# Two local-attention layers as single pieces with new orders at their seams, and the last centring as a product

## What was changed

- Both layers are written as one piece per engine, with explicit orders, in place of one block per layer with common step functions.
- At the end of attention (`turn`) each engine has its own order: the norms of chunks 0 and 1 use banks 0 and 1 and stand among the last three tiles, and the first hidden products stand among the last tile's work. GpSimd, not ScalarE, copies the shifted tokens of these two chunks. Later norms use bank 2.
- Layer 1's projections of tiles 0 to 2, their rotation and squares, the values of tiles 0 and 1, and the scores of tile 0 stand in rounds 2 to 7 of layer 0. They write buffers that lie on layer 0's spent weights and tables.
- In layer 1 GpSimd adds the layer's input to `X1` ahead of time (`join`), so that the last addition gives the sum at once. A product with the centring matrix in banks 0 and 1 takes the place of the transpose, the mean and the subtraction; the result is squared and scaled from PSUM. Each chunk's ending stands one round behind its product, in place of one batch.

```diff
+    two = lambda buf: buf[:, 0:2 * CH].rearrange("p (a n) -> p a n", a=2)
+    rc = (rc0[:], two(spent_main))
+    rs = (rs0[:], two(spent_rest))
+    qkr = (qkr0[:], tcos[:, 0].rearrange("p t a d -> p (t a d)").rearrange("p (a n) -> p a n", a=2))
+    sq = (sq0[:], tsin[:, 0].rearrange("p t a d -> p (t a d)").rearrange("p (a n) -> p a n", a=2))
+    gel = (spent_main[:, 2 * CH:3 * CH], spent_rest[:, 2 * CH:3 * CH], wo[:, 0].rearrange("p m n -> p (m n)"))
...
+    BW2 = 7
+    def norm_bank(c):
+        return c if c < 2 else 2
+    def slot(c, k):
+        i = 3 * c + k
+        return (0, 1) if i == 1 else ((3, 4) if i % 2 == 0 and i else (5, 6))
...
-    def centre_sum(dve, b, c):
-        z = ps[:, BZ, :].rearrange("p (t d) -> p t d", d=D)
-        dve.wait_ge(s_t, zn(b, c, 1))
-        nc.vector.tensor_reduce(mu[:, c, :], z, AX.X, ALU.add).then_inc(s_m, 1)
-        dve.wait_ge(s_m, zn(b, c, 1))
-        nc.vector.tensor_scalar(mu[:, c, :], mu[:, c, :], 1.0 / D, None, ALU.mult).then_inc(s_m2, 1)
-        dve.wait_ge(s_m2, zn(b, c, 1))
-        nc.vector.tensor_tensor(zc[:, c], z, mu[:, c, :].unsqueeze(2).to_broadcast([P, TC, D]),
-                                ALU.subtract).then_inc(s_c, 1)
...
+        def shifted_tokens(l, c):
+            b, o = place(c)
+            pool.wait_ge(x1_r, l * N + TC * (c + 1))
+            pool.wait_ge((add_r, rn_r)[c], (l + 1) * N)
+            nc.gpsimd.tensor_copy(h2[0:D // 2, c % 2, :], X1[0:D // 2, b, o:o + CH]).then_inc(h2_r, 1)
+            nc.gpsimd.tensor_copy(h2[D // 2:D, c % 2, :], X1[D // 2:D, b, o - 1:o - 1 + CH]).then_inc(h2_r, 1)
+            pool.wait_ge(h2_r, 2 * (l * M + c) + 2)
...
+        def join(c):
+            b, o = place(c)
+            x = XS[:, b, o:o + CH]
+            pool.wait_ge(x1_r, N + TC * (c + 1))
+            nc.gpsimd.tensor_tensor(x, x, X1[:, b, o:o + CH], ALU.add).then_inc(s_x, 1)
...
+        def squares_of_sum(c):
+            act.wait_ge(s_t, c + 1)
+            if c:
+                act.wait_ge(s_v, c)
+            nc.scalar.activation(zs, ps[:, c % 2, :].rearrange("p (t d) -> p t d", d=D), ACT.Square).then_inc(s_q, 1)
...
+            else:
+                dve.wait_ge(s_x, c + 1)
+                if c == 0:
+                    dve.wait_ge(va_bef[(N - 1) % 4], copied(L * N - 1))
+                if c >= 2:
+                    dve.wait_ge(s_t, c - 1)
+                nc.vector.scalar_tensor_tensor(ys[:, c % 2:c % 2 + 1, :], ps[:, BW2:BW2 + 1, :], b2[:, l:l + 1],
+                                               XS[:, b:b + 1, o:o + CH], ALU.add, ALU.add).then_inc(s_y, 1)
...
+        def scale_sum(c):
+            dve.wait_ge(s_r, c + 1)
+            if c >= 2:
+                dve.wait_ge(s_out[c % 2], 16 * (c // 2))
+            nc.vector.tensor_tensor(zo[:, c % 2], ps[:, c % 2, :].rearrange("p (t d) -> p t d", d=D),
+                                    zr[:, c % 2, :].unsqueeze(2).to_broadcast([P, TC, D]), ALU.mult).then_inc(s_o, 1)
...
+            keep_centred(l, 0)
+            scale(l, N - 1)
+            residual(l, N - 4)
+            largest(l, N - 2)
+            variance(l, 0)
+            output(l, N - 3)
+            keep_centred(l, 1)
+            norm(l, 0)
+            residual(l, N - 3)
+            largest(l, N - 1)
+            variance(l, 1)
+            output(l, N - 2)
+            rest_of_norm(l, 0)
+            norm(l, 1)
+            residual(l, N - 2)
+            output(l, N - 1)
+            rest_of_norm(l, 1)
+            hidden(l, 0, 0)
+            hidden(l, 0, 1)
+            residual(l, N - 1)
+            hidden(l, 0, 2)
...
+        def round(l, c):
+            ahead, mid = c + 2 < M, c + 1 < M
+            if mid:
+                hidden(l, c + 1, 0)
+            if l == 0 and c == 6:
+                sum_squares(1, 1)
+            if ahead:
+                variance(l, c + 2)
+            if mid:
+                hidden(l, c + 1, 1)
+            if ahead:
+                norm(l, c + 2)
+            if l == 1 and c:
+                sum_variance(c - 1)
+            if mid:
+                hidden(l, c + 1, 2)
+            if ahead:
+                rest_of_norm(l, c + 2)
+            if l == 0 and c == 3:
+                rotate(1, 0)
+            if l == 0 and c == 4:
+                sum_squares(1, 0)
+            if l == 0 and c == 5:
+                rotate(1, 1)
+            if l == 0 and c == 7:
+                scale(1, 1)
+                rotate(1, 2)
+            layer_output(l, c)
+            if l == 0 and c == 5:
+                scale(1, 0)
+            if l == 0 and c == 7:
+                largest(1, 0)
+                sum_squares(1, 2)
+            if l == 1 and c:
+                scale_sum(c - 1)
...
+        def project_in(l, c, k):
+            g, i = l * M + c, 3 * c + k
+            o, m = HCH[k]
+            if k == 0:
+                pe.wait_ge(hnm_r, g + 1)
+            if i == 0:
+                pe.wait_ge(e_r, 2 * (l + 1) * N)
+            if i == 1:
+                pe.wait_ge(hn_r, g + 2)
+            if i == 2:
+                pe.wait_ge(on_r, (l + 1) * N)
+            if i >= 3:
+                pe.wait_ge(hid_r, 3 * l * M + i - (2 if i == 3 else 1))
...
+        def project_back(l, c):
+            g = l * M + c
+            if c:
+                pe.wait_ge(*((s_y, c) if l == L - 1 else (x_r, g + M)))
+            else:
+                pe.wait_ge(ot_r, (l + 1) * N)
+            for k, (o, m) in enumerate(HCH):
...
+        def centre_sum(c):
+            pe.wait_ge(s_y, c + 1)
+            if c >= 2:
+                pe.wait_ge(s_o, c - 1)
+            for t in range(TC):
+                last = nc.tensor.matmul(ps[:, c % 2, t * P:(t + 1) * P], ys[:, c % 2, t * P:(t + 1) * P], centre[:],
+                                        start=True, stop=True)
+            last.then_inc(s_t, 1)
+        def attend(l, t):
+            if 0 <= t + 4 < N:
+                queries_keys(l, t + 4)
+            if t >= 0:
+                transpose_output(l, t)
+            if 0 <= t + 2 < N and not (l and t == -2):
+                transpose_queries_keys(l, t + 2)
+            if 0 <= t + 1 < N:
+                transpose_probs(l, t + 1, 0)
+            if t >= 0:
+                project_out(l, t)
+            if 0 <= t + 2 < N:
+                scores(l, t + 2)
+            if 0 <= t + 1 < N:
+                transpose_probs(l, t + 1, 1)
+            if 0 <= t + 3 < N:
+                values(l, t + 3)
+            if 0 <= t + 1 < N:
+                mix(l, t + 1)
+        def turn(l):
+            centre_tokens(l, 0)
+            transpose_output(l, N - 4)
+            transpose_queries_keys(l, N - 2)
+            transpose_probs(l, N - 3, 0)
+            project_out(l, N - 4)
+            scores(l, N - 2)
+            transpose_probs(l, N - 3, 1)
+            values(l, N - 1)
+            variance(l, 0)
+            mix(l, N - 3)
+            centre_tokens(l, 1)
+            transpose_output(l, N - 3)
+            transpose_queries_keys(l, N - 1)
+            spread_rstd(l, 0)
+            transpose_probs(l, N - 2, 0)
+            project_out(l, N - 3)
+            scores(l, N - 1)
+            transpose_probs(l, N - 2, 1)
+            variance(l, 1)
+            mix(l, N - 2)
+            transpose_output(l, N - 2)
+            spread_rstd(l, 1)
+            transpose_probs(l, N - 1, 0)
+            project_out(l, N - 2)
+            transpose_probs(l, N - 1, 1)
+            project_in(l, 0, 0)
+            mix(l, N - 1)
+            project_in(l, 0, 1)
+            transpose_output(l, N - 1)
+            project_in(l, 0, 2)
+            project_out(l, N - 1)
+        def round(l, c):
+            ahead, mid = c + 2 < M, c + 1 < M
+            if mid:
+                project_in(l, c + 1, 0)
+            if ahead:
+                centre_tokens(l, c + 2)
+            if l == 0 and c == 6:
+                values(1, 0)
+            if l == 1 and c:
+                centre_sum(c - 1)
+            if mid:
+                project_in(l, c + 1, 1)
+            if ahead:
+                variance(l, c + 2)
+            if mid:
+                project_in(l, c + 1, 2)
+            if ahead:
+                spread_rstd(l, c + 2)
+            if l == 0 and c == 7:
+                transpose_queries_keys(1, 0)
+                values(1, 1)
+            project_back(l, c)
+            if l == 0 and c in (2, 4, 6):
+                queries_keys(1, (c - 2) // 2)
+            if l == 0 and c == 7:
+                scores(1, 0)
+        last_batch["pe"](lambda t: attend(0, t))
+        for l in range(L):
+            for t in range(-1, N - 4):
+                attend(l, t)
+            turn(l)
+            for c in range(M):
+                round(l, c)
+        centre_sum(M - 1)
```

More of the change, by code:

```diff
@@ L119, in build @@
         masksb = sb("masksb", [P, 2, 2, P], BF16)
+        with ExitStack() as whole:
+            spent_main = sb("spent_main", [P, 3 * INNER], stack=whole)
```

(186 more changed lines are left out.)

1020 lines of the change are left out of this document (437 added, 583 removed).

## What the kernel has to compute

```python
# D 128, 8 heads of 64, window 64, HID 341; B 4, N 1024, DEPTH 2
def _layer(x, wqkv, qs, ksc, wo, lg, lb, w1, b1, w2, b2):
    h = shift_token(x)                 # second half of the features comes from the token before
    q, k, v = jnp.split(h @ wqkv, 3, axis=-1)
    q, k, v = (to_heads(q), to_heads(k), to_heads(v))
    q = l2norm(q) * qs
    k = l2norm(k) * ksc
    q, k = rotary_xpos(q, k)
    o = local_attention(q, k, v)       # softmax over own block and the 64 tokens before it
    o = o.transpose(0, 2, 1, 3).reshape(b, n, INNER)
    x = x + o @ wo
    h = shift_token(x)
    mu = h.mean(-1, keepdims=True)
    var = h.var(-1, keepdims=True)
    h = (h - mu) / jnp.sqrt(var + 1e-05) * lg + lb
    h = h @ w1 + b1
    a, g = jnp.split(h, 2, axis=-1)
    h = a * jax.nn.gelu(g, approximate=False)
    return x + h @ w2 + b2

x = L0_attn_x
x = _layernorm(x + _L0_attn_ref(x, ...), axis=-1)   # full attention with relative positions
x = _layernorm(x + _L0_ffn_ref(x, ...), axis=-1)    # two of the local layers above
```

## The kernel as it stood

| | |
|---|---|
| time before, median of 3 | 952.94 us (948.22 to 953.64) |
| profiled execution, its own time | 956.4 us |
| its span | 954.6 us |
| mean granted TensorE clock | 0.961 |
| TensorE busy | 872.8 us (91%) |
| VectorE busy | 677.8 us (71%) |
| ScalarE busy | 632.5 us (66%) |
| GpSimd busy | 549.8 us (58%) |

### One profiled run, no edit

How to read it: one execution, slowest core, us unless ns; L and a number is a source line. 1 busy time by engine, 2 the same in 40 slices (tenths; PEclk the granted TensorE clock), 3 DMA queues, 4 the chain that set the end, 5 groups by cost and what they waited for, 6 DMA issues and landing times.

```text
span 954.6 us, 21625 instructions
## 1 busy us (share of the span) xinstructions
PE 872.8 (91%) x8575; PEld 706.1 (74%) x8575; DVE 677.8 (71%) x1050; ACT 632.5 (66%) x1374; POOL 549.8 (58%) x303
## 2 busy tenths in 40 slices
PE   5999999988999999999879988999999999789873
PEld 4878787876888888888656756888888888666542
DVE  6355555549899999999424568999999999236774
ACT  2446464645788888888557746888888888556540
POOL 3517373626677767776215668767776776126663
PEclk9799999999999999999889998999999999889995
DMA  7201000101212221111101002221222111000001
GB/s 243 61 1 45 12 23 1 23 1 42 48 38 47 47 46 42 40 35 37 24 1 23 1 1 46 46 47 36 46 47 46 36 36 38 22 1 1 23 23 44
DMA packets 28852, 33.77 MB, mean 35 GB/s; under 512 B 6312, under 2 KB 17490, under 8 KB 28498
## 3 DMA queue, kind: packets, MB, share of 16 engines
q1 hardware_dynamic: 26866, 29.91, 13.0%
q10 hardware_dynamic: 1888, 2.49, 0.8%
HBM read 9.05 MB, written 2.10 MB: 12 GB/s over the span
## 4 chain that ended last, share of the span: by engine, by line
PE 79%; DVE 8%; ACT 5%; issue 4%; POOL 2%; DMA 1%; POOLq 0%; SPq 0%; ACTq 0%; DVEq 0%
PE ps L1352 7%; PE ps L1473 7%; PE ps L1439 6%; PE ps L1376 6%; PE ps L1419 6%; PE ps L1343 6%; PE ps L1344 4%; PE ps L1345 4%; PE ps L1403 3%; PE ps L1699 3%; PE ps L1695 3%; PE ps L1696 2%; PE ps L1370 2%; PE ps L830 2%; PE ps L1725 2%
## 5 line engine op out<-in xcount | busy, mean ns | idle before, releaser
L1179 POOL TENSOR_TENSOR qkr<-rc,rs 128x1024 f32<-128x1024 f32 x64 | 152.3, 2379 | 114.0 <-DVE qkn L1297 112.3
L1181 POOL TENSOR_TENSOR rn<-ss,mhalf 128x16 f32<-128x16 f32 x64 | 186.3, 2911 | 28.3 <-DVE ss L1319 27.4
L1206 ACT ACTIVATE prb<-ps,nmx 128x128 f32<-128x128 f32 x512 | 138.7, 390 | 1.1 <-DVE nmx L1268 0.9
L1198 ACT ACTIVATE pT<-ps 128x512 f32<-128x512 f32 x128 | 77.8, 608 | 69.3 <-PE ps L1352 69.2
L1283 DVE TENSOR_TENSOR rc<-ps,tcos 128x1024 f32<-128x1024 f32 x64 | 78.3, 1224 | 28.4 <-PE ps L1345 28.2
L1343 PE MATMUL ps<-wqkv_main,hT_rest 128*128 128x512 f32 x192 | 88.4, 460 | 4.1 <-ACT sq L1238 4.1
L1268 DVE TENSOR_REDUCE nmx<-ps 128x4 f32<-128x512 f32 x128 | 82.3, 684 | 12.7 <-PE ps L1376 12.7
L1297 DVE TENSOR_TENSOR qkn<-qkr,rn 128x1024 f32<-128x1024 f32 x64 | 84.7, 1323 | 6.0 <-POOL rn L1181 5.9
L1352 PE MATMUL ps<-ident,prb 128*128 128x128 f32 x512 | 85.1, 290 | 2.4 <-ACT oT L1220 1.4
L1473 PEld LDWEIGHTS ps<-VA,pT 128*64 128x64 f32 x1024 | 65.7, 139 | 23.2 <-issue 22.8
L1289 DVE TENSOR_TENSOR rs<-ps,tsin 128x512 f32<-128x512 f32 x128 | 81.8, 681 | 0.0
(11 more groups left out here) (199 smaller groups left out, 2207.1 us busy)
## 6 DMA issues: line engine op xcount, KB each, us to landing
VA<-VB SPq DMA_DIRECT2D x128, 130.0 KB, 2.3
hT<-XS SPq DMA_DIRECT2D x32, 128.0 KB, 2.3
out<-VB SPq DMA_DIRECT2D x8, 256.0 KB, 2.3
XS<-in_L_ffn_wqkv SPq DMA_DIRECT2D x2, 768.0 KB, 4.2
xin<-in_L_attn_x SPq DMA_DIRECT2D x3, 512.0 KB, 4.0
rel_q<-in_c_rel ACTq DMA_DIRECT2D x1, 1024.0 KB, 7.7
XS<-in_c_rot SPq DMA_DIRECT2D x1, 1024.0 KB
w<-in_L_ffn_w SPq DMA_DIRECT2D x1, 682.0 KB
```

The source lines that it names most:

```text
L1179: nc.gpsimd.tensor_tensor(qkr[:], rc[:], rs[:], ALU.add).then_inc(add_r, 1)
L1181: nc.gpsimd.tensor_tensor(rn16[:, j % 2, :], ss16[:, j % 2, :], mhalf[:], ALU.pow).then_inc(rn_r, 1)
L1206: last = nc.scalar.activation(prb[:, j % 2, k, :], ps[:, BS + f, h * P:(h + 1) * P], ACT.Exp, bias=nmx[:, k:k + 1])
```

## On the chip

Faster: a run takes 3.9% less time than it did.

The changed kernel takes 913.96 us (median of 4, 913.88 to 915.08) against 952.5 us before (median of 4, one more than in the table of the time before); the ratio is 0.9606, 95% interval 0.9575 to 0.9637. Its profiled execution took 915.08 us, with a span of 913.2 us and a mean granted clock of 0.982.

What follows compares the result with a forecast made beforehand. TensorE, busy 91% of the span, was taken to bound the kernel, so only seam losses could be won. Gains of 9 + 8 + 6 + 9 + 7 = 39 us gave 914 us, range 897 to 934.

Steps and rivals of the forecast that it cites:

- 9 and 8 us for the seams: Attention to feed-forward: early norms in own banks win back 9 of 13.5 us in layer 0, 8 us in layer 1.
- 6 us for layer 1's early start: Layer 1's start, 560 to 580 us: three projections and first scores fill it from feed-forward rounds, 6 us back.
- The prediction's own doubt: Seam orders are fixed queues: one late operand, such as GpSimd's copied shifted tokens, holds everything behind it; no size given.
- The last layer's rounds: 9 us forecast: Last layer: banks 0 and 1, centring by a product, three fewer VectorE operations per chunk; 9 us back.
- The end: 7 us forecast: After the last product: four chunk endings took 14.2 us, one of about 7 us remains; 7 us back.
- The opposite risk: Fixed orders put VectorE or GpSimd waits into feed-forward rounds, 16 of 2.5 us, clock falling: 958 us; slower, chance 0.03.

## Looking back

### Why the prediction was right, and where its steps were off

The kernel takes 914.0 us, as forecast (range 897 to 934), and what bounds it was read rightly: TensorE is busy without a break in attention, so only the seams, the last rounds and the end could shorten it. The single terms were worse than their sum: the gains at the two seams were forecast too small, the early start of layer 1 had the wrong sign, and they cancelled. That the forecast of 39 us met the 38.5 us between the medians so closely is luck. The stretches below are cut at the same pieces of work in the two profiled executions, whose spans differ by 41.4 us; some 3 us of that may be scatter of the clock.

1. **Main cause: the two seams from attention to feed-forward, 27.4 of the span's 41.4 us.** From VectorE's addition of the 28th of attention's 32 tiles to its addition of the first feed-forward chunk's result they took 55.9 and 55.5 us before and take 42.6 and 41.5 us now. TensorE was idle for 10.9 and 10.8 us of them and is now for 3.0 and 3.4; for the same products it was busy 45.0 and 44.7 us and is now 39.6 and 38.1. The cause is that the operands of the first two chunks' norms came late and that the second of these norms stood behind the last tiles' waits in place of filling them. Before, ScalarE copied the first chunk's shifted tokens (the input of its norm) behind eight exponentials of 2.06 us in all. In layer 0 TensorE stood 2.8 us before the centring product, the first product of that norm, and later 2.5 us before the variance, and for 6.6 us after each wait the granted clock was 0.53 and 0.54. With only these copies put back on ScalarE the kernel took 930.4 us: a wait of 2.8 us and the low clock came back, and the seams were 6.9 and 7.8 us longer. With only the first hidden products moved behind the last tile it took 919.4 us (seams 1.6 and 2.7 us longer), and with the second chunk's norm moved there too 929.6 us (3.2 and 3.4 us more of seam in its profiled execution). The three added up make 11.7 and 13.9 us, nearly the whole gain of 13.3 and 14.1; that is a sum over three runs, and no single run undoes all three. Nor does a run tell the change of engine for the copies from their earlier place, or the second norm's early place from its own bank.

2. **The term that was mis-sized: 9 and 8 us for the seams.** For layer 0 idle time and the clock's cost had been summed to 13.5 us from two windows of 20 us, and then a third was taken off as a discount that no row supported; the measured gain was 13.3 us. For layer 1 the one window of 820 to 840 us held only half of the loss (8.3 us); the rest of the seam, 807.7 to 820 and 840 to 863.2 us, held 8.0 us more (6.6 idle and 1.4 of clock), which the forecast had only as "some idle on either side". By the same sum, over the whole seam, the kernel before lost 16.3 and 16.2 us at the two seams, and the changed one still loses 4.6 and 3.4. Not all of the loss went, so the two windows' 13.5 us and the measured 13.3 us agree in part by chance.

3. **The step that failed: 6 us for layer 1's early start.** The argument was that VectorE and GpSimd have room in the rounds. From the second chunk's result to layer 1's first tile the time rose from 75.1 to 78.2 us: the rounds took 61.3 us in place of 48.1, and the start behind them 16.9 in place of 27.0. With the start put back to its old place inside the new kernel it was 78.4 us, and the kernel took 914.9 us: the early start is worth nothing as it is written. The cause is order, not load. In the fourth round ScalarE stood 2.7 us before the squares of a projection that VectorE rotated last, with the next round's token copies behind them, and TensorE stood 3.4 us for the copies. With the squares called one round later the stretch took 73.6 us and the kernel 910.4 us, 4.8 us of the stretch less than with the old place in the new kernel: with that order the early start pays, though less than the 6 us of the forecast, and only 1.5 us against the kernel before. The prediction's own doubt, a fixed queue in which a late operand holds everything behind it, named the kind of loss, though for GpSimd and VectorE and not for ScalarE; the sum left it out. Why the old start takes 78.4 us in the new kernel and took 75.1 in the old one is settled only so far: the same 422 products, no more idle time, a granted clock of 0.89 against 0.95.

4. **The last layer's rounds: 9 us forecast, 12.8 measured.** The step named three things together: own banks, a product that centres, and with it three VectorE operations fewer. With the old arithmetic (transpose, mean and subtraction) in the new banks and order the rounds took 7.7 us more and the kernel 923.9 us. So the product is 60% of this gain. Its removal of VectorE work counts because that work stood ahead of the next norm in VectorE's queue: TensorE waited 1.0 us in each of five rounds for `hn_main`, the normalised chunk as ScalarE writes it for the next product, while VectorE as a whole was not full (52.0 of 72.1 us). Within that work, the mean's multiplication took 0.9 us longer in each of five rounds because GpSimd was at work, so much of the wait may be that collision and not the three operations' own length; no run separates them. The other 5.1 us are the difference that is left, for own banks, new order and the layer's input added ahead by GpSimd together; no run takes these apart.

5. **The end: 7 us forecast, 6.1 measured** (14.2 to 8.1 us after the last addition). One ending in place of four was right.

6. **The opposite risk.** Waits of 2.5 us in all 16 feed-forward rounds did not come: in layer 0 only the rounds with layer 1's work in them slowed, and in layer 1's rounds TensorE's most frequent wait is 0.6 us, in five of them.

The Trainium skill, "TensorE: Matmul & The Clock Gate", section "HAM oscillation — how this bites in real kernels", describes a kernel whose TensorE falls back to half rate after each wait for data, so that every wait is paid again in slow products. The trace of the kernel before agrees for the two longest waits of its first seam: granted clocks of 0.53 and 0.54 behind waits of 2.8 and 2.5 us. The same page of the Trainium skill, section "Architectural detail: the array is 16× 32×32, not 1× 128×128", calls ScalarE's and VectorE's queues "strict FIFO"; the 2.7 us that ScalarE stood before the squares, with the copies behind them, agree.

### What to carry to other kernels

At a seam, look first for copies and squares that stand in one engine's queue behind the old stage's work although their inputs are long there; moving two chunks' copies to an engine with room (GpSimd was busy for 14.7 of 55.9 us there) was worth 14.7 of the seams' 27.4 us here. Charge a wait of TensorE with the slow products behind it, and sum the loss over the whole seam, not over one window of it; a discount needs a row that supports it. When a stage is started early inside another, the test is not whether each engine has free time but whether any call waits in a queue ahead of work that the host stage needs; cutting both traces at the same pieces of work shows within a few rows which stretch paid for it.

### What was not expected of the hardware

The same tiny VectorE operation on a 128x4 tile took very different times, by what GpSimd did. The mean's multiplication in the kernel with the old arithmetic (duration in ns: shortest, median, longest):

```profile
L1502 DVE TENSOR_SCALAR mu<-mu x8: 169/1072/1077, 846.5 to 914.5; 128x4 f32<-128x4 f32 x8
```

One such multiplication in the kernel before, and the variance's multiplication on a tile of the same size in the changed kernel, each with GpSimd's operation beside it (start us, us):

```profile
942.47 1.26 POOL L1037 TENSOR_TENSOR VA<-XS 128x512 f32<-128x512 f32 x1 [2.50 <-PE ps L1045]
943.08 0.67 DVE L1057 TENSOR_SCALAR mu<-mu 128x4 f32<-128x4 f32 x1
```

```profile
869.56 1.29 POOL L1127 TENSOR_TENSOR hid_rest<-hid,hid_main 128x512 fp32r<-128x512 f32 x1
870.41 0.47 DVE L1498 TENSOR_SCALAR zv<-zv 128x4 f32<-128x4 f32 x1
```

VectorE's operation ended at 943.75 and 870.88 us, 0.02 and 0.03 us after GpSimd's (943.73 and 870.85). This holds throughout. Of the 16 multiplications of the mean in the two kernels that have them, the 10 long ones (0.67 to 1.08 us) began while a GpSimd operation on a 128x512 tile was running, and the 6 short ones (0.17 us) began with GpSimd idle. The variance's multiplication took 0.17 us in all 8 cases in each of those two kernels, always with GpSimd idle; in the changed kernel six of its 8 fall into such a GpSimd operation and end 0.03 to 0.04 us after it, five of them after 0.47 us. So in none of these cases did VectorE's operation end before GpSimd's. It is not so for every pair: inside GpSimd's power on a 128x8 tile (1.64 us) a VectorE operation on a 128x8 tile took its 0.17 us, and no run changes one engine's work alone to say what the pairs differ in.

It goes the other way too: GpSimd's copy of 64x512 took 0.60 us, but 1.67 us at 463.25 us in the changed kernel, where VectorE had begun a multiplication of a 128x1024 tile (1.23 us) at 463.22 us. In the kernel with the old arithmetic the collision made the three "small" operations cost about 2.4 us of VectorE's queue in a round, not 1.6.
